# An adaLN transformer block on 8 cores: the attention stage in a written-out order of calls, modulation rows shared out anew, bias and second LayerNorm in parts

### What does this kernel compute?

```
mod = (silu(c) @ wmod).reshape(4, 6, 1, 1024)       # c: 4 x 1024, wmod: 1024 x 6144
sa, ca, ga, sb, cb, gb = mod[:, 0], ..., mod[:, 5]
ga, gb = sign(ga) * max(|ga|, 0.25), sign(gb) * max(|gb|, 0.25)
h = layernorm(x) * (1 + ca) + sa                    # x: 4 x 512 x 1024, float32
q, k, v = split(h @ w_qkv.T + b_qkv)                # 8 heads of 64
scores = k @ q.T, causal mask (-10000), softmax over the keys
x = x + ga * ((attn @ v) @ w_o.T + b_o)
h = layernorm(x) * (1 + cb) + sb
x = x + gb * ((silu(h @ W_gate.T) * (h @ W_up.T)) @ W_down.T)    # d_ff 2752
```

### What was edited?

The loops over the 12 attention units are replaced, on every engine, by a written-out list of calls in a new order. GpSimd takes 12 instead of 10 modulation blocks, and VectorE 12 instead of 14 in the attention stage; ScalarE copies silu(c) into two PSUM banks, and eight of VectorE's blocks read it from there. The low parts of the four V weights move from GpSimd to VectorE. The row of the output bias is split into a high and a low part, and the K=1 float32 matmul that adds it becomes two on split operands. The O projection is cut into pairs 0 to 2 and pair 3; the second LayerNorm's input for s = 0 is transposed before the last two attention units end; its high and temporary parts are both written by ScalarE for half of the columns, two columns at a time, with their low parts on VectorE.

```diff
-STREAM += [("mod", (GA, k)) for k in range(DK)]
-BEFORE_O = 8
-STREAM += NORM2[:BEFORE_O]
+for _k in range(DK):
+    STREAM += [("mod", (GA, _k)), NORM2[_k]]
 STREAM += [("w", O0 + n) for n in range(N_O)]
-STREAM += NORM2[BEFORE_O:]
+STREAM += NORM2[DK:]
 for _n in range(N_MLP):
     STREAM.append(("w", MLP0 + _n))
...
-POOL_MODS = [(GA, _k) for _k in range(DK)] + [NORM2[n][1] for n in (11, 14)]
-
-ACT_STEPS = (2, 2, 2, 2, 0, 0, 0, 0, 1, 1, 0, 0)
-DVE_STEPS = (0, 0, 2, 2, 2, 2, 2, 2, 1, 1, 0, 0)
+POOL_MODS = [(GA, _k) for _k in range(DK)] + [NORM2[n][1] for n in (9, 11, 13, 15)]
+
 DVE_MODS = [m for m in MOD_ORDER if m not in POOL_MODS]
+PSUM_MODS = range(2 * DK, 2 * DK + 8)
+S_BANK = 4
...
+LO_BY_POOL = [12, 13, 14, 15, 16, 17, 18, 19, 20]
+LO_BY_VECTOR = list(range(N_QK)) + [8, 9, 10, 11] + list(range(MLP0 + EARLY_MLP, MLP0 + N_MLP))
...
             multiply_mod(0)
             multiply_mod(1)
-            tail_diagonal(0)
             multiply_mod(2)
             multiply_mod(3)
-            tail_diagonal(1)
             multiply_mod(4)
             multiply_mod(5)
             multiply_mod(6)
+            tail_diagonal(0)
+            tail_diagonal(1)
             multiply_mod(7)
+            weight_lo(12)
+            weight_lo(13)
+            multiply_mod(8)
             tail_diagonal(2)
-            weight_lo(O0)
             tail_diagonal(3)
             join_values(0)
-            weight_lo(O0 + 1)
             join_values(1)
-            weight_lo(O0 + 2)
+            weight_lo(14)
+            weight_lo(15)
             join_values(2)
             join_values(3)
-            weight_lo(O0 + 3)
-            multiply_mod(8)
             join_values(4)
             multiply_mod(9)
-            for u in range(5, N_UNITS - 1):
-                join_values(u)
-            for n in range(MLP0, MLP0 + 2):
-                weight_lo(n)
-            join_values(N_UNITS - 1)
-            def mlp_input_lo(s):
-                pool.wait_ge(h2_hi, s + 1)
-                c = slice(0, DK // 2)
-                G.tensor_tensor(h2[:, c, s, 1, :], h2_tmp[:, c, :], h2[:, c, s, 0, :].bitcast(F32), ALU.subtract
-                                ).then_inc(h2_lower, 1)
-
-            weight_lo(MLP0 + 2)
-            mlp_input_lo(0)
-            weight_lo(MLP0 + 3)
-            weight_lo(MLP0 + EARLY_MLP - 1)
-            mlp_input_lo(1)
+            multiply_mod(10)
+            multiply_mod(11)
+            join_values(5)
+            join_values(6)
+            join_values(7)
+            weight_lo(16)
+            weight_lo(17)
+            join_values(8)
+            join_values(9)
+            join_values(10)
+            join_values(11)
+            weight_lo(18)
+            weight_lo(19)
+            weight_lo(20)
...
+            def silu_to_psum():
+
+                act.wait_ge(k_lo, PAIRS)
+                COPY(ps[:, S_BANK:S_BANK + 2, :].rearrange("p b c -> p (b c)"), s_row[:]).then_inc(s_copied, 1)
...
+            def output_bias_hi():
+                act.wait_ge(bo_loaded, 16)
+                act.wait_ge(w_used, O0)
+                COPY(bias_row(0), bo_row.rearrange("p (k t) -> p k t", k=DK)).then_inc(bo_hi, 1)
...
+            def mlp_input_hi(s, k):
+
+                if k % 4 == 0:
+                    act.wait_ge(h2_full, 2 * s + k // 4 + 1)
+                if k == 0:
+                    act.wait_ge(mod2_ready, 1)
+                    if s:
+                        act.wait_ge(h2_lower, N_PAIRED)
+                A(h2_tmp[:, k, :], ps[:, t_bank(s) + k // 4, P * (k % 4):P * (k % 4) + P], ACT.Identity,
+                  bias=mod_c[:, SB, k:k + 1], scale=mod_c[:, CB, k:k + 1])
+                A(h2[:, k, s, 0, :], ps[:, t_bank(s) + k // 4, P * (k % 4):P * (k % 4) + P], ACT.Identity,
+                  bias=mod_c[:, SB, k:k + 1], scale=mod_c[:, CB, k:k + 1]).then_inc(h2_hi, 1)
...
+            weight_hi(8)
+            weight_hi(9)
+            weight_hi(10)
+            key_hi(0)
+            weight_hi(11)
+            query_hi(0)
+            query_hi(1)
+            key_hi(1)
+            query_hi(2)
+            query_hi(3)
+            key_hi(2)
+            sum_mod(0)
+            key_hi(3)
+            silu_to_psum()
             value_hi(0)
             exponents(0)
+            sum_mod(1)
+            sum_mod(2)
+            sum_mod(3)
+            exponents(1)
             value_hi(1)
-            for u in range(N_UNITS):
-                probs_hi(u)
-                if u + 1 < N_UNITS:
-                    exponents(u + 1)
...
+            probs_hi(11)
+            normalise_values(9)
+            mlp_input_hi(0, 0)
+            mlp_input_hi(0, 1)
+            mlp_input_hi(0, 2)
+            transposed_values_hi(1)
+            mlp_input_hi(0, 3)
+            normalise_values(10)
+            normalise_values(11)
+            weight_hi(18)
+            weight_hi(19)
             transposed_values_hi(2)
-            for n in range(MLP0 + 3, MLP0 + EARLY_MLP):
-                weight_hi(n)
-
-            for s in range(OWN):
-                act.wait_ge(h2_full, 2 * s + 1)
-                act.wait_ge(mod2_ready, 1)
...
+                s = s_row[:]
+                if n in PSUM_MODS:
+                    if n == PSUM_MODS[0]:
+                        dve.wait_ge(s_copied, 1)
+                    s = ps[:, S_BANK:S_BANK + 2, :].rearrange("p b c -> p (b c)")
+                V.scalar_tensor_tensor(out=t, in0=t, scalar=1.0, in1=s, op0=ALU.mult, op1=ALU.mult,
...
-            for u in range(N_UNITS):
-                probs_lo(u)
-                if u + 2 < N_UNITS:
-                    row_max(u + 2)
-                denominators(u)
-                mods(DVE_STEPS[u])
-                if u < 2:
-                    value_lo(u + 2)
-                if u == 5:
-                    dve.wait_ge(mod_sum, DK)
-                    bound_gate(GA, ga_ready)
-                if u == 8:
...
+            def mlp_input_lo(s, k):
+
+                dve.wait_ge(h2_hi, 2 * N_PAIRED * s + k + 2)
+                c = slice(k, k + 2)
+                V.tensor_tensor(h2[:, c, s, 1, :], h2_tmp[:, c, :], h2[:, c, s, 0, :].bitcast(F32), ALU.subtract
+                                ).then_inc(h2_lower, 1)
...
+            weight_lo(8)
+            weight_lo(9)
+            weight_lo(10)
+            weight_lo(11)
+            key_lo(0)
...
+            denominators(0)
+            modulate(16)
+            modulate(17)
+            row_max(1)
+            row_max(2)
+            modulate(18)
+            modulate(19)
+            value_lo(1)
+            row_max(3)
+            denominators(1)
+            denominators(2)
+            modulate(20)
+            modulate(21)
+            row_max(4)
+            probs_lo(0)
+            probs_lo(1)
+            value_lo(2)
+            value_lo(3)
+            modulate(22)
+            row_max(5)
+            row_max(6)
+            probs_lo(2)
+            modulate(23)
+            modulate(24)
+            modulate(25)
...
+            modulate(26)
+            modulate(27)
+            residual(0, 0)
+            residual(0, 1)
             normalise(0)
-            for n in (1, 2):
-                transposed_values_lo(n)
+            probs_lo(10)
+            scale_ready()
+            probs_lo(11)
             mlp_input(0)
-            for dh in range(2):
-                residual(1, dh)
-                row_stats(1, dh)
+            mlp_input_lo(0, 0)
+            mlp_input_lo(0, 2)
+            denominators(11)
+            transposed_values_lo(1)
+            transposed_values_lo(2)
+            residual(1, 0)
+            residual(1, 1)
             normalise(1)
             mlp_input(1)
+            mlp_input_lo(1, 0)
+            mlp_input_lo(1, 2)
...
-            def output_bias(dh):
-                mm(ps[:, 4 + dh, :], ones_row, bo_row[:, 512 * dh:512 * dh + 512], start=True, stop=False)
-
-            def output_products(s, dh):
-                pe.wait_ge(vt_lo, 1 if s == 0 else 3)
-                for p in range(PAIRS):
+            def output_bias(s, dh):
+                if s == 0:
+                    pe.wait_ge(bo_lo, 1)
+                    pe.wait_ge(row_evac if dh == 0 else vt_lo, 2 if dh == 0 else 1)
+                else:
+                    pe.wait_ge(h2_upper, 1)
+                    pe.wait_ge(h2_lower, N_PAIRED)
+                c = slice(4 * dh, 4 * dh + 4)
+                mm(ps[:, 4 + dh, :].rearrange("p (k t) -> p k t", k=4), ones_r[0:1, :], bias_row(0)[:, c, :], start=True,
+                   stop=False)
+                mm(ps[:, 4 + dh, :].rearrange("p (k t) -> p k t", k=4), ones_r[0:1, :], bias_row(1)[:, c, :], start=False,
+                   stop=False)
+
...
+            mlp_transpose(0, 0)
+            mlp_transpose(0, 1)
             values_transpose(1)
-            pe.wait_ge(vals_ready, N_UNITS)
+            head_values(10)
+            head_values(11)
+            output_bias(1, 0)
+            output_bias(1, 1)
```

(226 more changed lines are left out.)

175 lines of the change are left out of this document (86 added, 89 removed).

### Where does the old version spend its time?

One profiled execution on the slowest core, in us unless ns is written; L12 is line 12 of the kernel. 1 busy time (PEld: TensorE's weight loads), 2 busy tenths in 40 slices (PEclk: granted clock), 3 DMA queues, 4 the chain that ended last, 5 costly groups with the idle time before them and its releaser, 6 DMA issues.

```text
span 377.5 us, 4661 instructions; the slowest of 8 cores (375.0 to 377.5 us)
## 1 busy us (share of the span) xinstructions
PE 331.0 (88%) x1660; PEld 273.4 (72%) x1660; DVE 257.2 (68%) x424; ACT 171.4 (45%) x310; POOL 75.6 (20%) x53
## 2 busy tenths in 40 slices
PE   3159999998797779779679999999999999999993
PEld 1148887786576447648578888888888888888882
DVE  3888885659698923836658777777765666666525
ACT  2254556477662404432157455544454545554420
POOL 0000009894392801455110000000000000000002
PEclk9999999999556558659869999999999999999999
DMA  7999999634987653050308778978886466620002
GB/s 211 325 329 285 338 303 346 231 113 128 291 258 269 225 166 111 1 161 7 112 2 246 241 245 245 271 256 250 251 236 199 156 184 182 203 70 0 3 0 112
DMA packets 20331, 71.36 MB, mean 189 GB/s; under 512 B 2642, under 2 KB 2642, under 8 KB 20308
## 3 DMA queue, kind: packets, MB, share of 16 engines
q1 hardware_dynamic: 20308, 71.07, 60.0%
HBM read 70.01 MB, written 1.05 MB: 188 GB/s over the span
## 4 chain that ended last, share of the span: by engine, by line
PE 66%; DVE 15%; ACT 5%; issue 4%; DMA 3%; DVEq 3%; POOL 3%; SPq 0%; ACTq 0%
PE ps L1055 19%; PE ps L834 10%; PE ps L1056 10%; PE ps L835 9%; PE ps L836 9%; DVE raw L599 6%; DMA x_other<-x_in 2%; POOL aw_l L304 2%; PE ps L1068 2%; PE ps L952 1%; DVEq L647 1%; PE ps L963 1%; DMA raw<-w_o 1%; ACT ht_h L423 1%; DVE ht_l L654 1%
## 5 line engine op out<-in xcount | busy, mean ns | idle before, releaser
L1055 PE MATMUL ps<-h,mlp_w 128*128 128x512 f32 x312 | 110.9, 398 | 0.0
L1056 PE MATMUL ps<-h,mlp_w 128*128 128x256 f32 x312 | 87.6, 281 | 0.0
L605 DVE TENSOR_TENSOR mlp_w<-raw,mlp_w 128x1024 fp32r<-128x1024 f32 x60 | 73.4, 1223 | 15.1 <-ACT mlp_w L397 15.0
L1055 PEld LDWEIGHTS ps<-h,mlp_w 128*128 128x128 f32 x312 | 58.6, 188 | 14.3
L397 ACT CAST mlp_w<-raw 128x1024 fp32r<-128x1024 f32 x65 | 67.6, 1046 | 0.0
L1056 PEld LDWEIGHTS ps<-h,mlp_w 128*128 128x128 f32 x312 | 58.9, 189 | 0.7
L599 DVE SCALAR_TENSOR_TENSOR raw<-raw,s_row 128x1024 f32<-128x1024 f32 x38 | 52.7, 1413 | 0.0
L375 POOL TENSOR_TENSOR y_sb<-y_sb,x_own 128x512 f32<-128x512 f32 x2 | 2.6, 1278 | 180.3 <-DVE y_sb L824 180.3
L834 PE MATMUL ps<-mlp_w,a_h 128*128 128x512 f32 x84 | 33.1, 394 | 0.0
L835 PE MATMUL ps<-mlp_w,a_h 128*128 128x512 f32 x84 | 32.9, 392 | 0.0
L836 PE MATMUL ps<-mlp_w,a_l 128*128 128x512 f32 x84 | 32.7, 389 | 0.0
(11 more groups left out here) (148 smaller groups left out, 636.1 us busy)
## 6 DMA issues: line engine op xcount, KB each, us to landing
raw<-w_mlp SPq DMA_DIRECT2D x65, 512.0 KB, 5.1
raw<-w_mod SPq DMA_DIRECT2D x48, 512.0 KB, 9.4
raw<-w_qk SPq DMA_DIRECT2D x8, 512.0 KB, 12.6
raw<-w_v SPq DMA_DIRECT2D x4, 512.0 KB, 13.0
raw<-w_o SPq DMA_DIRECT2D x4, 512.0 KB, 6.4
x_other<-x_in SPq DMA_DIRECT2D x2, 512.0 KB, 5.9
x_own<-x_in SPq DMA_DIRECT2D x2, 512.0 KB, 6.3
y_out<-y_sb SPq DMA_DIRECT2D x4, 256.0 KB, 2.5
```

Of the source, the lines that this page charges most:

```text
L605: V.tensor_tensor(lo, slot(("w", n)), hi.bitcast(F32), ALU.subtract).then_inc(lo_dve, 1)
L1055: mm(ps[:, bank, :], wh[:, c], h2[:, k].rearrange("p s a t -> p (s a t)"), start=k == 0, stop=False)
L1056: last = mm(pair_half(ps[:, bank, :], 0), wl[:, c], h2[:, k, :, 0, :], start=False, stop=k == DK - 1)
```

### What were the times without the change?

| | before |
|---|---|
| measured time | 380.41 us (380.19 to 381.34) |
| the profiled execution's own time | 379.33 us |
| span of the profile, slowest core | 377.5 us |
| spans of all cores | 375.0 to 377.5 us |
| mean granted TensorE clock, by core | 0.903 to 0.921 |
| busy: PE, DVE, ACT, POOL | 331.0, 257.2, 171.4, 75.6 us |

### What happened to the run time?

Faster: a run takes 6.4% less time than it did.

The changed kernel takes 356.22 us (median; 355.53 to 357.36) against 380.55 us (380.19 to 381.34) for the kernel before on the same chip: ratio 0.9361, 95% interval 0.9328 to 0.9393. The forecast was 366 us (357 to 376): the right side, 10 us too little of the gain, and 0.8 us more gain than the range allowed.

What follows compares the result with a forecast made beforehand. The prediction took a chain back and forth between engines to bound attention, and TensorE the MLP. Modulation blocks, bias and two LN2 terms summed to about 14.5 us, all on the path, giving 366 us, range 357 to 376 us.

Steps and rivals of the forecast that it cites:

- the clock left out of the sum: TensorE in attention: whether its clock stays up better with fewer gaps was given no size, only widening the range downwards.
- 6 us for the blocks taken out of the chain: Attention softmax chain: VectorE's modulation blocks, pieces of 4.35 and 6.48 us, mostly moved early beside V products; 6 us gained.
- the sum of 14.5 us: Attention stage: gains from modulation blocks, bias, and LN2 of both s = 0 and s = 1, all on the path.
- the way to a slower kernel that the forecast had named: Engine lists: needed step behind one awaiting late block or O weights; about 385 us; chance 0.10 slower by over 0.3%.
- The bias: Output bias: eight matmul instructions on split operands take less than half of 7.1 us, so 3 to 4 us go.
- LN2 of the first rows: LN2 of s = 0: TensorE's empty time, 172.5 to 176.2 us, filled by doing this under late attention work; 3.5 us.
- LN2 of the other rows: LN2 of s = 1, on VectorE in the chain at 185 us, starts sooner; 1 to 2 us gained.

### Why the prediction had the right side and too small a gain

**What made the kernel faster.** The main cause is where the modulation blocks stand on the engines' lists, together with the O weights that follow them in the ring. In the changed kernel, with silu(c) read from SBUF, putting these blocks and weights (and GpSimd's first two tail diagonals) back to their old places on all engines made it 15.1 us slower (ratio to the kernel before 0.9409 and 0.9806; medians 358.9 and 373.4 us), and its chain again had 14.7 us of blocks between 109 and 134 us. The shares of the three are not separated. Adding the bias by a float32 matmul again costs 4.0 us, LN2 of the first 128 rows behind attention again costs 4.0 us, silu(c) from SBUF 1.8 us (not clear of noise). That makes 24.9 us, against 24.3 us measured for the whole change. The sum doesn't prove the rest of the new order worthless: each price is that of taking one part out of the changed kernel, and the largest is paid only with the rest in place, as the early blocks alone gained nothing among the old loops (below).

**Where TensorE idles and at which clock: right about the stage, and the clock left out of the sum.** The forecast took the attention stage as bound by a chain through VectorE and let a better clock only widen the range. Between the two kernels TensorE's idle time fell by 12.4 us and its busy time by 14.3 us with as many matmul instructions (3.5 to 4.0 us of it are the bias), with half-clock time down from 65.3 to 32.9 us per core. Of the 15.1 us for the blocks, the two traces show 6.4 us as idle and 10.9 us as busy time (17.3 us by their mean spans). How much of those 10.9 us the chain would have felt at full clock in the same order is open: with a gap of TensorE filled by matmuls of no use, half-clock time fell by 8.6 us and the kernel's time did not move by more than its scatter of about 3 us.

**The step that failed: 6 us for the blocks taken out of the chain.** The forecast counted 6 of the 10.8 us in two pieces of the chain as gained, less VectorE's new work on the V weights. The run that put the blocks back says 15.1 us, 9.1 us more, and that is nearly all of the 9.8 us by which the sum of 14.5 us fell short. The two pieces were not all: the same chain of the kernel before has two more,

```profile
104.50 2.27 DVE raw L599 x3
...
131.43 2.35 DVE raw L599 x2
```

which makes 15.4 us in four pieces. The blocks that stayed on the changed kernel's chain stand ahead of 87 us. A sum of pieces is not yet a price, as another step can take their place; the run is what prices them.

The pieces were also longer than the blocks' own work, as VectorE and GpSimd had held each other up. The kernel before, both engines from 122 to 130 us (start us, us, engine, line, operation):

```profile
122.84 2.35 POOL L304 TENSOR_TENSOR aw_l<-raw,aw_h 128x1024 fp32r<-128x1024 f32 x1
...
123.02 3.25 DVE L599 SCALAR_TENSOR_TENSOR raw<-raw,s_row 128x1024 f32<-128x1024 f32 x1
125.15 3.35 POOL L310 TENSOR_TENSOR raw<-raw,s_row 128x1024 f32<-128x1024 f32 x1
...
126.21 3.38 DVE L599 SCALAR_TENSOR_TENSOR raw<-raw,s_row 128x1024 f32<-128x1024 f32 x1
```

A block alone takes 1.2 us. The one at 123.02 ends 1.1 us after GpSimd's first instruction; GpSimd's next, 2.35 us long when alone, ends 2.2 us after that block; and the next block 1.1 us after that. Each waited for the other, in turn. The 14 blocks took 1747 ns in the mean, 7.4 us more than at 1.22 us each. In the changed kernel none of the eight blocks with one input in PSUM took more than 1.22 us on any core; of the four others the longest took 3.09 us. With silu(c) put back in SBUF, blocks of up to 3.4 us came back, VectorE was busy for 6.1 us more, and the kernel lost only 1.8 us (not clear of noise), with the blocks early, beside TensorE's V products. Moved back late they stood in the chain, and VectorE was busy for a further 7.0 us (255.3 to 262.3 us, means of the cores), of which the 20 blocks took 2.0 us; the low part of the bias row took 3.3 us and not 1.2 us. Of the gate's five small instructions on 128x8 elements two took over 2 us (2.14 and 2.23 us), but one did (2.22 us) in the changed kernel too. How much of the 15.1 us is the stretch and how much the plain length of the blocks is not separated, and neither is what the 27.8 us more of half-clock time in that run add.

The Trainium skill, SBUF — State Buffer, section "SBUF: two separate sides", says that VectorE with two SBUF inputs and a GpSimd instruction that reads SBUF use a pair of ports that one holds for its whole instruction while the other waits. The trace agrees: in the rows above each engine's instruction is longer by about the time that the other's still had to run. The eight blocks with one input in PSUM took 1.20 to 1.22 us each, and with that input in SBUF up to 3.4 us.

**Moving the blocks pays only with the rest.** The forecast treated the parts as terms of a sum. In the kernel before, the same stream with eight blocks early and the loops kept gained nothing (ratio 0.9991, interval 0.9963 to 1.0019): TensorE waited 5.2 us for the low part of V, a wait that the kernel before doesn't have, and a piece of 6.46 us ahead of the values' transposes stayed in the chain. In the changed kernel, blocks late without GpSimd's and ScalarE's lists fitted to it took 389.4 us, with one wait of 13.1 us. That is the way to a slower kernel that the forecast had named, a fixed list that holds a needed step behind one that waits for a late block, and it is real: with GpSimd's and ScalarE's lists fitted too, that wait was gone and the kernel took 373.4 us.

**The bias: right in size.** The output bias, added by split matmuls in place of float32 ones, was forecast to give 3 to 4 us; with the float32 form put back alone the kernel lost 4.0 us. Its eight instructions were busy for 3.4 us in place of 6.9 us (means of the cores), as forecast. With the float32 form back in the changed kernel they took 5.9 us, so 2.5 of the 4.0 us are theirs, and the other 1.5 us are less than the scatter of the run.

**LN2 of the first rows: about the right size, for a wrong reason.** The forecast had 3.5 us from a time in which "TensorE has nothing" (172.5 to 176.2 us), and 1 to 2 us for LN2 of the other rows. Together 5 us, and the run gives 4.0 us. But TensorE was not idle there. In the kernel before, 171 to 178 us on TensorE:

```profile
172.21 0.48 PE L834 MATMUL ps<-aw_h,vt_h 128*128 128x512 f32 x1
172.53 0.40 PE L835 MATMUL ps<-aw_l,vt_h 128*128 128x512 f32 x1
...
174.81 0.39 PE L836 MATMUL ps<-aw_h,vt_l 128*128 128x512 f32 x1
175.75 0.36 PE L1068 MATMUL ps<-h,mlp_w 128*128 128x256 f32 x1 [0.56 <-POOL h L364]
```

It ran the second half of the O projection and then waited 0.56 us for the low part. A chain names what released the next piece; it does not say that the other engines were idle meanwhile. With LN2 of the first rows put back late, which cost 4.0 us, the waits that came up at the end of the attention stage were other ones: 2.5 us for low parts of the probabilities, 1.7 us for the O projection's buffer, 1.6 us for attention values.

### What carries over to other kernels?

When two engines share a port, compare the longest with the shortest of the same instruction: 3.38 us beside 1.20 us is a wait that no list of waits shows, and one operand in PSUM takes it away. In a stage of in-order lists that feed each other through one ring, move a block of work on every engine at once or not at all: moving the modulation blocks gained nothing among the old loops, and moving them back cost 15 us with all lists fitted and 30 us with GpSimd's and most of ScalarE's kept. And before a wait in the chain is counted as a gap of TensorE, look at what TensorE ran in it.

### What did the runs show of the hardware?

A wait of TensorE brought on a stretch at half clock: filling it (2.1 to 3.2 us, by core) with 16 matmuls cut the mean half-clock time of a core from 32.9 to 24.3 us, with nothing else changed. The Trainium skill, TensorE: Matmul & The Clock Gate, section "What's actually happening", has the clock at one of 1.2 and 2.4 GHz, by how busy TensorE has been. The traces agree on the two levels: every clock record of the nine profiled executions is 0.5 or 1.0 of full speed.

The time of the kernel did not measurably move with it (357.3 us against 356.2 us, intervals overlapping): TensorE finished sooner and then waited 1.8 to 2.3 us for VectorE. A lower half-clock time is therefore not yet a gain.
